# Row maxima and their shift by block of 512 queries, two maxima in every tick; half of the value projection moved into the attention loop

### What does this kernel compute?

```python
x = L0_attn_a_x                                    # (1, 2048, 128)
x = x + _L0_attn_a_ref(_layernorm(x), ...)         # linear attention, 16 heads of 8
x = x + _L0_ffn_ref(_layernorm(x), ...)            # 128 -> 384 -> 128, silu(gate) * up
x = x + _L0_attn_b_ref(_layernorm(x), ...)         # softmax attention, 16 heads of 64
x = x + _L0_ffn_ref(_layernorm(x), ...)
...
def _L0_attn_b_ref(x, W_w, W_b, out_w, out_b):     # here b = 1, n = 2048
    qkv = x @ W_w.T + W_b
    Q, K, V = jnp.split(qkv, 3, axis=-1)
    q, k, v = map(split_heads, (Q, K, V))
    dots = jnp.einsum('bhik,bhjk->bhij', q, k) * DH ** (-0.5)
    attn = jax.nn.softmax(dots, axis=-1)
    out = jnp.einsum('bhij,bhjk->bhik', attn, v)
    return out.transpose(0, 2, 1, 3).reshape(b, n, H * DH) @ out_w.T + out_b
```

### What was edited?

Maxima and shift go by block of 512 queries: 16 maxima, then a shift of four rows of 128. Every tick holds two maxima, of the block that lies 12 ticks ahead (24 maxima of head 0 come before the loop, the last 12 ticks have none), and a block's shift is made three ticks before its first scores. The shift no longer adds a row of the high part: the maxima use a copy of the queries, `qm`, whose upper half is zeros and whose lower half is the high part of q. Projections of the next head move from ticks 0 to 3 to ticks 15 to 18. The values of heads 8 to 15 (16 products) become side jobs of heads 1 to 4, stored and split by VectorE; before the loop VectorE splits half of the value tiles. The low parts that VectorE takes move from ticks 29 and 30 to 8 and 24.

```diff
-MAX_FROM = 3
-MAX_TO = 28
-SHIFT_AT = 29
+TICKS = HEADS * HEAD
+MAX_AHEAD = 12
+PROJ_AT = 15
 SPLIT_AT = 8
+VALUES_AT = (1, 10, 24, 27)
-LOW_DVE = (29, 30)
+LOW_DVE = (8, 24)
...
+def tick_jobs(t):
+    v, n = t % HEAD, t // HEAD
+    jobs = [("max", m // 64, m % 64) for m in range(2 * (t + MAX_AHEAD), 2 * (t + MAX_AHEAD) + 2)
+            if m // 64 < HEADS]
+    if PROJ_AT <= v < PROJ_AT + 4 and n + 1 < HEADS:
+        jobs.append(("proj", n + 1, v - PROJ_AT))
+    if v % 8 == 5 and (t + 3) // HEAD < HEADS:
+        jobs.append(("shift", (t + 3) // HEAD, (t + 3) // 8 % 4))
+    if 1 <= n <= 4 and v in VALUES_AT:
+        jobs.append(("value", 4 * (n - 1) + VALUES_AT.index(v), 0))
+    for kind, at in (("turn", 44), ("out", 46)):
+        i, rest = divmod(t - at, 8)
+        if i >= 0 and rest == 0 and i % 8 < 4 and i // 8 < HEADS // 2:
+            jobs.append((kind, i // 8, i % 8))
+    return tuple(jobs)
+
+FIRST_JOBS = tuple([("proj", 0, b) for b in range(4)] + [("max", 0, m) for m in range(2 * MAX_AHEAD)]
+                   + [("shift", 0, 0)])
...
+                    sp.dma_start(qm[i][DH:P, cols], k1[i][DH:P, cols]).then_inc(qm_in[b], 16)
...
+            def place_shift(n, b):
+                if b == 0:
+                    sp.wait_ge(k_lo_in, n * 16 + 16)
+                sp.wait_ge(shift_ready, 4 * n + b + 1)
+                sp.dma_start(q2[n % 2][0:1, b * BLK:(b + 1) * BLK].rearrange("o (t n) -> o t n", t=4), shift[:]
+                             ).then_inc(shift_in, 16)
...
-                    return pe.matmul(out, k1[i][:, t * P:(t + 1) * P], k2[i][:, cols(kb)], start=True, stop=True)
+                    return pe.matmul(out, qm[i % 2][:, t * P:(t + 1) * P], k2[i % 2][:, cols(kb)], start=True, stop=True)
+                if kind == "value":
+                    tile, w = slice(i * P, (i + 1) * P), slice(BLK, 2 * BLK)
+                    return product(out, xn_hi[:, tile], xn_lo[:, tile], wv_hi[:, w], wv_lo[:, w])
                 if kind == "shift":
-                    return pe.transpose(out[0:NT, 0:P], neg_max[:], ident)
+                    return pe.matmul(out[0:4, 0:P], neg_max[:], ident16[:], start=True, stop=True)
...
+                if t < TICKS:
+                    if t % 8 == 0:
+                        pe.wait_ge(shift_in, (t // 8 + 1) * 16)
...
-                    if job[2] == 4 * NT - 1:
+                    if job[2] % 16 == 15:
+                        four = job[2] // 16
                         dve.wait_ge(aux_used, m + 1)
-                        link(nc.vector.tensor_reduce(row_max[:], maxes[:], AX, ALU.max))
+                        link(nc.vector.tensor_reduce(row_max[:], maxes[:, 4 * four:4 * four + 4, :], AX, ALU.max))
...
+                elif kind == "value":
+                    tile = v_all[:, 8:16, n, :]
+                    src = src.rearrange("p (h d) -> p h d", d=DH)
+                    link(nc.vector.tensor_copy(tile[:, :, 0:DH], src))
+                    nc.vector.tensor_tensor(tile[:, :, DH + 1:VW], src, tile[:, :, 0:DH], ALU.subtract
+                                            ).then_inc(aux_used, 1)
```

More of the change, by code:

```diff
@@ L65, in head_jobs, with bank_of, bank_free @@
 @cache
[L66 to L82, removed]
-@cache
[L86 to L104, removed]
+def tick_jobs(t):
[15 more added lines that the diff above has]
+                   + [("shift", 0, 0)])
+LAST = TICKS + 7
+JOBS = FIRST_JOBS + tuple(j for t in range(LAST) for j in tick_jobs(t))
+JOB_AT = {j: m for m, j in enumerate(JOBS)}
+def bank_of(m):
+    return 4 + m % 4 if m < len(FIRST_JOBS) else AUX_BANKS[(m - len(FIRST_JOBS)) % 3]
+@cache
+def bank_free(m):
+    return max([k + 1 for k in range(max(m - 8, 0), m) if bank_of(k) == bank_of(m)], default=0)
 def max_operands(n):
@@ L110, in max_operands, with low_on_dve, low_count @@
     return 4 * four + t, kb
[L113 to L117, removed]
+@cache
+def low_on_dve(t):
+    return t % 3 == 1 if t >= TICKS - MAX_AHEAD else t % HEAD in LOW_DVE
+@cache
+def low_count(t, dve):
+    return sum(low_on_dve(q) == dve for q in range(t + 1))
 def block_program(nc, a):
@@ L151, in block_program, with halves @@
         ones_col = sb("ones_col", [P, 1])[:]
-        with nc.sbuf_tensor("ff_parts", [P, 8 * BLK], F32R) as t, nc.sbuf_tensor("wv_parts", [P, 8 * BLK], F32R) as u:
-            ff_parts, wv_parts = t, u
-        k1, k2, q1, q2 = zip(*([sb(f"{n}_{i}", [P, T], F16) for n in ("k1", "k2", "q1", "q2")] for i in range(2)))
+        with nc.sbuf_tensor("ff_parts", [P, 8 * BLK], F32R) as t:
+            ff_parts = t
+        def halves(*names):
+            return [sb(n, [P, T], F16) for n in names]
+        k1_0, q1_0, q2_0, k1_1, q1_1, q2_1 = halves("k1_0", "q1_0", "q2_0", "k1_1", "q1_1", "q2_1")
+        k1, q1, q2 = (k1_0, k1_1), (q1_0, q1_1), (q2_0, q2_1)
+        k2, qm = halves("k2_0", "k2_1"), halves("qm_0", "qm_1")
+        ident16 = sb("ident16", [P, P], F16)
+        wv_parts = sb("wv_parts", [P, 4 * BLK], F32R)
         w_ff = sb("w_ff", [P, 2, 3 * FH * P], F32R)
         h_last = sb("h_last", [P, 2, BLK], F32R)
-        w_sq = sb("w_sq", [P, H2, P])
         top, top_row, kq_scale, exp_scale, shift_c = (
@@ L165, in block_program @@
         v_all = v_flat[:].rearrange("p (h t v) -> p h t v", h=H2, t=NT)
+        with nc.sbuf_tensor("w_sq", [P, H2, P], F32) as t:
+            w_sq = t
         v_head = [sb(f"v_head{i}", [P, NT, VW], F16) for i in range(2)]
@@ L272, in block_program @@
         k2_in = [sem(f"k2_in{b}") for b in range(NB)]
-        q1_in, k_row_in, k_lo_in = sem("q1_in"), sem("k_row_in"), sem("k_lo_in")
+        qm_in = [sem(f"qm_in{b}") for b in range(NB)]
+        q1_in, k_lo_in = sem("q1_in"), sem("k_lo_in")
+        ident16_ready, v_hi_done, v_lo_dve = sem("ident16_ready"), sem("v_hi_done"), sem("v_lo_dve")
         shift_ready, shift_in = sem("shift_ready"), sem("shift_in")
@@ L281, in block_program, with first_maxes @@
         stored = sem("stored")
[L284 to L336, removed]
+        def first_maxes(i):
+            n = 3 * (i - 6)
+            return range(NB + max(n, 0), NB + max(min(n + 3, 2 * MAX_AHEAD), 0))
         block = ctx.enter_context(nc.Block())
@@ L385, in spread @@
                         sp.dma_start(q1[i][DH:P, cols], k1[i][DH:P, cols]).then_inc(q1_in, 16)
+                for b in range(NB):
+                    sp.wait_ge(qm_in[b], n * 16 + 16)
                 sp.wait_ge(q1_in, n * 64 + 64)
[L387 to L394, removed]
@@ L405, in _ @@
+            load_w(0)
+            load_w(1)
+            spread(0)
             place_shift(0, 0)
[L406 to L409, removed]
+            sp.wait_ge(v_lo_done, NT // 2)
+            sp.wait_ge(v_lo_dve, NT // 2)
+            sp.wait_ge(ones_done, 5)
+            load_v(0)
             load_wo(0)
-            spread(1, 1)
-            def pair_moves(g, last):
-                def max_done(v0, b):
-                    p = next(p for p in range(v0 + ROT, v0 + HEAD) if maxes_in(p % HEAD) >= 16 * b + 16)
-                    before = aux_before(p, last) + 16 * b + 16 - maxes_in(p % HEAD - 1)
-                    return g * AUX_PAIR + before
[L422 to L428, removed]
-                    load_ff()
-                    return
-                load_w(1, g * 2 + 3)
-                spread(0, g * 2 + 2)
-                sp.wait_ge(pv_done, g * PAIR + HEAD)
-                load_v(0, g * 2 + 2)
-                spread_lo(0, g * 2 + 2, lambda b: max_done(HEAD, b))
-                place_shift(0, g * 2 + 2)
-                spread(1, g * 2 + 3)
-                sp.wait_ge(pv_done, g * PAIR + PAIR)
-                load_v(1, g * 2 + 3)
-                sp.wait_ge(aux_used, g * AUX_PAIR + aux_before(ROT + PAIR, False))
-                load_wo(g + 1)
@@ L443, in _ @@
-            for g in range(NP - 1):
-                pair_moves(g, False)
-            pair_moves(NP - 1, True)
+            for n in range(HEADS):
+                if n + 1 < HEADS:
+                    if n:
+                        sp.wait_ge(pv_done, n * HEAD)
+                    if n + 1 == HEADS // 2:
+                        sp.wait_ge(aux_used, JOB_AT[("value", NT - 1, 0)] + 1)
+                    load_v(n + 1)
+                place_shift(n, 1)
+                if n % 2 == 0 and n:
+                    sp.wait_ge(aux_used, JOB_AT[("out", n // 2 - 1, 3)] + 1)
+                    load_wo(n // 2)
+                if n + 2 < HEADS:
+                    load_w(n + 2)
+                place_shift(n, 2)
+                if n + 1 < HEADS:
+                    spread(n + 1)
+                place_shift(n, 3)
+                if n + 1 < HEADS:
+                    place_shift(n + 1, 0)
@@ L446, in _ @@
+            for i in range(2):
+                sp.wait_ge(v_in[i], NP * 16)
+            load_ff()
             for b in range(NB):
@@ L637, in times_v, with side @@
                 last.then_inc(pv_done, 1)
+            def side(m):
+                kind, n, b = JOBS[m]
```

(216 more changed lines are left out.)

170 lines of the change are left out of this document (33 added, 137 removed).

### Where does the old version spend its time?

The page is one execution under the profiler, slowest core; times in us unless marked ns, Lnnn a source line. Parts: engine busy times, 40 slices in busy tenths (PEclk is TensorE's granted clock), DMA queues, the critical chain, the costliest instruction groups (busy, mean ns, idle before and its releaser), DMA issues.

```text
span 1448.0 us, 37917 instructions
## 1 busy us (share of the span) xinstructions
PE 1349.1 (93%) x16382; PEld 853.6 (59%) x16382; DVE 1057.7 (73%) x1575; ACT 1166.3 (81%) x1196; POOL 1134.7 (78%) x618
## 2 busy tenths in 40 slices
PE   5799689999999999999999999999999999999988
PEld 1545345566656666666656665666566656666636
DVE  6744697787887878787778787887787878784333
ACT  1234369899898989898989898989898989899944
POOL 3314568889897979797979797979798979797745
PEclk8799899999999999999999999999999999999989
DMA  4000002010101010101010101010101010100000
GB/s 128 0 1 3 22 8 58 9 40 8 44 7 42 8 44 7 42 6 46 5 44 5 46 5 44 6 44 7 42 7 42 10 27 22 35 15 20 2 1 30
DMA packets 31336, 35.60 MB, mean 25 GB/s; under 512 B 8640, under 2 KB 22976, under 8 KB 31168
## 3 DMA queue, kind: packets, MB, share of 16 engines
q1 hardware_dynamic: 28800, 31.83, 8.1%
q10 hardware_dynamic: 2368, 1.33, 0.3%
HBM read 6.73 MB, written 1.05 MB: 5 GB/s over the span
## 4 chain that ended last, share of the span: by engine, by line
PE 78%; DVE 14%; POOL 4%; issue 3%; DMA 1%; ACT 1%; ACTq 0%; DVEq 0%; POOLq 0%
PE ps L604 14%; PE ps L618 13%; PE ps L619 13%; PE ps L633 8%; PE ps L635 8%; PE ps L631 8%; DVE maxes L1047 5%; POOL p_lo L1195 3%; DVE neg_max L1051 3%; PE ps L484 2%; PE ps L486 2%; PE ps L485 2%; PE ps L611 2%; PE ps L460 1%; DVE q L1041 1%
## 5 line engine op out<-in xcount | busy, mean ns | idle before, releaser
L1195 POOL TENSOR_TENSOR p_lo<-p,p_hi 128x1024 f16<-128x1024 f32 x472 | 995.1, 2136 | 155.4 <-ACT p_hi L829 146.2
L1047 DVE TENSOR_REDUCE maxes<-ps 128x1 f32<-128x512 f32 x1024 | 671.5, 689 | 120.2 <-PE ps L604 116.5
L825 ACT ACTIVATE p<-ps,exp_scale 128x1024 f32<-128x1024 f32 x512 | 576.4, 1126 | 101.7 <-PE ps L619 77.1
L829 ACT ACTIVATE p_hi<-ps,exp_scale 128x1024 f16<-128x1024 f32 x512 | 573.6, 1120 | 0.0
L631 PE MATMUL ps<-v_head,p_hi 128*128 128x65 f16 x4096 | 434.7, 194 | 3.4 <-POOL p_lo L1195 2.4
L633 PE MATMUL ps<-v_head,p_hi 128*128 128x64 f16 x4096 | 435.0, 196 | 0.0
L635 PE MATMUL ps<-v_head,p_lo 128*128 128x65 f16 x4096 | 432.7, 193 | 0.0
L631 PEld LDWEIGHTS ps<-v_head,p_hi 128*128 128x128 f16 x4096 | 383.2, 97 | 72.5 <-issue 20.2
L633 PEld LDWEIGHTS ps<-v_head,p_hi 128*128 128x128 f16 x4096 | 383.1, 98 | 56.0 <-issue 11.7
L618 PE MATMUL ps<-q,k 128*128 128x512 f16 x1024 | 392.4, 383 | 7.7 <-ACT p_hi L829 5.9
L604 PE MATMUL ps<-k 128*128 128x512 f16 x1024 | 386.3, 381 | 7.0 <-DVE maxes L1047 6.3
(11 more groups left out here) (160 smaller groups left out, 1005.5 us busy)
## 6 DMA issues: line engine op xcount, KB each, us to landing
v_head<-v_all SPq DMA_DIRECT2D x16, 516.0 KB, 3.0
q<-k SPq DMA_DIRECT2D x64, 128.0 KB, 2.3
k<-k SPq DMA_DIRECT2D x64, 64.0 KB, 1.9
k<-q SPq DMA_DIRECT2D x64, 64.0 KB, 1.9
xT_sb<-in_xT SPq DMA_DIRECT2D x4, 256.0 KB, 6.8
wkq<-in_wkq SPq DMA_DIRECT2D x16, 64.0 KB, 2.0
out_xT<-xT_sb SPq DMA_DIRECT2D x4, 256.0 KB, 2.4
v_all<-in_wgu SPq DMA_DIRECT2D x2, 384.0 KB, 6.1
```

The source lines that it names most:

```text
L825: nc.scalar.activation(p32[:, p % RING, :], src, ACT.Exp, scale=exp_scale[:])
L829: nc.scalar.activation(p_hi[:, p % RING, :], src, ACT.Exp, scale=exp_scale[:]).then_inc(hi_done, 1)
L1047: ins = nc.vector.tensor_reduce(maxes[:, t, kb:kb + 1], src, AX, ALU.max).then_inc(aux_used, 1)
L1195: nc.gpsimd.tensor_tensor(p_lo[:, p % RING, :], p32[:, p % RING, :], p_hi[:, p % RING, :], ALU.subtract).then_inc(lo_pool, 1)
```

### How long did it take before?

| | |
|---|---|
| median of 3 runs | 1456.04 us (1453.92 to 1456.43) |
| profiled execution: its own time | 1449.83 us |
| profiled execution: its span | 1448.0 us |
| mean granted TensorE clock | 0.969 |
| busy: TensorE, VectorE, ScalarE, GpSimd | 1349.1, 1057.7, 1166.3, 1134.7 us |
| reductions of maxima, 1024 in all | 671.5 us of VectorE |
| first exponential's table load starts at | 219.21 us |

### What happened to the run time?

The kernel now needs 1.2% less time.

The changed kernel took 1434.67 us (median of 4 runs, 1433.75 to 1441.56), the kernel before 1454.98 us: a ratio of 0.9877, 95% interval 0.9837 to 0.9918, 20.3 us faster. The profiled execution took 1435.59 us (span 1433.5). The profiled execution of the kernel before (1449.83 us) was one of its shortest, so the two spans lie 14.5 us apart and not 20.3.

A forecast was written before the change was run, and what follows sets the result against it. TensorE was taken to pace the loop, and VectorE's queue of maxima to delay its start. Savings of 17 us at the start and 14 us in the loop, some 31 us less a little for jitter, gave 1427 us, range 1405 to 1450.

The forecast's parts named there:

- The start: Before the loop, VectorE's queue of 64 maxima, some 44 us, falls to about 22 us of work; 17 us saved.
- the moves of data: Before the loop, moves bound the start once the maxima are cut, so the loop begins near 202 us.
- The values: In the loop, 16 value products at 0.65 us; moved maxima and values together cost 19 us of TensorE, partly absorbed.
- The loop: Attention loop, paced by TensorE: 1164 us before, 1150 us after, 14 us saved.
- TensorE's wait for the shift at a head's end: In the loop, 21.6 us in 13 waits should vanish, because each block's shift has three ticks.
- 18 us of waits on VectorE: In the loop, 18 us added for remaining waits, chiefly on VectorE, busy some 60 to 65 us per head.
- TensorE's own work: In the loop, ticks, 1000 maxima, projections, value products, turns and outputs add up to 1127 us of TensorE.
- the forecast's sum: In the loop, TensorE's 1127 us plus 5 us for the last twelve ticks, bounded by ScalarE: 1132 us.
- The strongest case named for slower: In the loop, VectorE backs up in loaded ticks, each head loses 4 us, 64 in all: about 1471 us; slower 0.07.

### Why was the prediction right in its total and wrong in its parts?

The forecast was 1427 us, in a range of 1405 to 1450; measured were 1434.67, 20.3 us faster than the kernel before. The direction and the range held, but the gain came from the start alone, and the loop, which was to give half of it, got longer.

**The start: right in mechanism, too small.** The prediction said that the first head's 64 maxima queue on VectorE ahead of the loop and that cutting them to 24 saves 17 us. The first exponential's table load came at 193.2 us instead of 219.2, 26.0 us earlier; counted from the second layer norm's end, the kernel needed 68.5 us before and 37.7 us after, 30.8 us less. This is the main cause of the measured gain: with all 64 maxima put back before the loop, and all else as changed, the kernel took 1456.25 us, the time of the kernel before (ratio 1.0014, 0.9994 to 1.0034). The prediction let the moves of data hold the start back to 202 us; they held TensorE for 4.83 us before the first scores (until 190.8 us), which is less.

**The values: a wash, close to what the sum had.** The prediction let 16 products cost 10 us of TensorE in heads 1 to 4. With all products back before the loop, the loop was 13.2 us shorter and began 11.7 us later, 1437.0 us in all.

**The loop: forecast 14 us shorter, measured 18.2 us longer.** This is the step that failed. The prediction said that TensorE's wait for the shift at a head's end, read as 21.6 us, would vanish because each block's shift has three ticks, leaving 18 us of waits on VectorE. The wait did vanish, but three ticks were no reason: the kernel before made its shift three ticks ahead too. Three things were missed.

1. *What the wait was.* It was a VectorE operation on 16 numbers per partition, `neg_max`, which scales the row maxima from SBUF to SBUF. In the loop it ended only with the instruction that GpSimd was working on, a low part of the exponentials of some 2.1 us: 1.6 us in one head, 3.85 us in the next, and 0.23 us with GpSimd idle. The change splits it in four: 64 operations of 1.48 us on 4 numbers per partition, 94.9 us of VectorE, which no term of the forecast held; all 63 in the loop ended with a low part. VectorE's load was not the trouble (843 us busy of the 1000 from 300 to 1300 us, 62 us in a head of 73.5, as forecast) but the place of one scaling in four. It falls right behind the four projections; after it TensorE waited 0.58 to 0.80 us for maxima, once in each head. With the scaling done on PSUM instead (and an fp32 turn) the changed kernel took 1407.73 us; with the fp32 turn alone 1428.69 us. So these operations cost the changed kernel 21 us, about what it gained over the kernel before. With PSUM as source the operation took 0.33 us, also in the middle of a low part (63 of 63). The Trainium skill, page "VectorE: DVE Perf Modes", section "Mode 2×_2P", says that the mode in which VectorE reads one tensor through both of its read ports is for SBUF operands and that PSUM has one read port only. The trace agrees in so far as the operation was held up with SBUF operands and not with PSUM as source; the ports themselves are not seen in it.
2. *What the old wait cost.* The list of waits gives 25.6 us (21.6 in the window that was read). Without the stuck operation the kernel before took 1415.98 us, 38 us less, and its loop 36.1 us less. Some ten of these were no wait: after 3.33 us of waiting the next 24 value matmuls started 0.055 us apart instead of 0.031 and the four score matmuls behind them 0.42 us apart instead of 0.22, 1.4 us more in all, at half the clock (a granted clock of 0.5, 1.2 GHz, from 875.3 to 878.7 us); seven such places make the ten us, by this estimate. Over the whole loop the granted clock was 0.987 before and 1.000 without the stuck operation. TensorE's timeline there, kernel before:

```profile
872.18 0.38 PE L619 MATMUL ps<-q,k 128*128 128x512 f16 x1
875.88 0.38 PE L606 MATMUL ps<-consts,neg_max 128*16 128x128 f32 x1 [3.33 <-DVE neg_max L1051]
876.06 0.26 PE L631 MATMUL ps<-v_head,p_hi 128*128 128x65 f16 x1
876.13 0.24 PE L633 MATMUL ps<-v_head,p_hi 128*128 128x64 f16 x1
876.18 0.24 PE L635 MATMUL ps<-v_head,p_lo 128*128 128x65 f16 x1
...
877.39 0.62 PE L618 MATMUL ps<-q,k 128*128 128x512 f16 x1
877.80 0.63 PE L619 MATMUL ps<-q,k 128*128 128x512 f16 x1
```

and the 20 us around it (window; its length and the busy time and count of TensorE, its weight loads, VectorE, ScalarE and GpSimd; granted clock; DMA share; GB/s):

```profile
860.00:880.00 20.00, 16.67 (x237) 10.88 (x236) 15.27 (x20) 15.41 (x16) 15.80 (x8) 0.91 0.04 9
```

3. *TensorE's own work.* A projection or value product of 512 columns was taken at 0.65 us. Its first matmul starts 0.42 us ahead of the second (0.34 in some), the others 0.23 and 0.24 us ahead of what follows; the 76 products in the loop take 65.2 us from start to start, some 16 us more than the sum had. A shift's matmul was not priced: it adds 0.24 us (0.11 as an fp32 turn), some 15 us over 63 of them.

With these two put into the forecast's sum (1132 us of TensorE and ScalarE, and 31 more) and 24.2 us of waits in place of 18, it gives 1187 us against 1181.9 measured; where the 5 us lie stays open.

The total came near in part by luck. The start saved 9 to 14 us more than forecast, and the stretch after the loop was 6.7 us shorter, which together make up about half of the loop's miss. That end is not the change's doing for certain: over all the kernels timed here it took 57.0 to 63.8 us, the longer the lower the granted clock in it (1.00 to 0.89). The same holds of the 4.8 us lost at the very start: kernels whose code is the same up to there reached the second layer norm's end at 152.2 to 156.8 us (granted clock from 80 to 150 us 0.95 and 0.90). What sets the clock in these two stretches was not tested.

The strongest case named for slower was that VectorE falls behind in the ticks that hold a projection and two maxima, and that each head loses 4 us. A tick with a projection took 2.6 to 3.1 us, but TensorE's own work in it is about as long (2.03 us and 0.86 for the products, 2.89). The waits came behind these ticks: TensorE waited 24.2 us for VectorE in the loop, 1.6 us a head, and some 11 us of it, for `o_sb` and mostly right after the four projections, stayed when the stuck operations were gone.

With the stuck operation out of both, the reordering is worth little: 1415.98 us in the old order, 1407.73 in the new, with intervals that overlap slightly. The new order begins its loop 29.5 us earlier and takes 25.2 us longer in it (1152.8 against 1127.6).

### What carries over to other kernels?

Before splitting or moving a chain that ends in a wait, look at how long its operations take against their size: 64 bytes per partition in 3.85 us is not work but a wait for another engine, and splitting multiplies it. In these two kernels a small VectorE scaling between SBUF operands beside a busy GpSimd was better done while the data was still in PSUM; in the kernel before that alone gave 38 us, nearly twice what the whole reordering gave. Work that a queue on one engine holds up before a loop is worth moving into the loop only where that queue sets the start: the maxima were, the values were not.

### What was not expected of the hardware?

- VectorE's `tensor_scalar` on 128x4 or 128x16 numbers took 0.23 us with GpSimd idle and up to 3.85 us beside it, where it sat through the rest of one low part of GpSimd and the whole of the next.
- VectorE's `tensor_reduce` on the same small tiles, SBUF to SBUF and just ahead of the scaling, was not held up: 48 of 64 in the changed kernel lie wholly within a low part, and all take 0.17 us.
- In the changed kernel the weight load of the shift's f16 matmul (128x4) started together with its matmul (809.62), where the score matmul's before it started 0.22 us ahead (809.09 against 809.31). TensorE's weight loads and matmuls at one shift:

```profile
809.09 0.10 PEld L562 LDWEIGHTS ps<-q,k 128*128 128x128 f16 x1
809.62 0.08 PEld L549 LDWEIGHTS ps<-ident,neg_max 128*4 128x4 f16 x1 [0.42 <-issue]
```

```profile
809.31 0.38 PE L562 MATMUL ps<-q,k 128*128 128x512 f16 x1
809.62 0.22 PE L549 MATMUL ps<-ident,neg_max 128*4 128x128 f16 x1
```

The matmul follows the one before it by 0.31 us; the fp32 turn of the same shape mostly does so by 0.22 us, and 64 of them instead made the kernel some 6 us faster.
- The first matmul of an fp32r product took 0.42 us to the next one (0.34 in 30 of the 76 in the changed kernel's loop), the other two 0.23 and 0.24 us.
